# A two-layer attention kernel: the residual x is added in columns, ahead of the second layer's output, instead of in rows behind it

## The edit

x is now loaded in columns (`xT_groups`), one group at a time, into `y` under the name `x_again`, at the boundary of the layers. GpSimd adds it to `x1T` once the group's x1 has been split for the second layer (`add_x`): for groups 0, 1 and 2 between its `keep_lo` of blocks 6, 10 and 14 of layer 0's last group, for group 3 behind them. Each load waits for the addition before it, since there is one buffer. In layer 1 the row loads, `add_rows` and the waits for a store ahead of a load are gone; the moments and the normalisation read the transposed rows in PSUM, and the moments, the normalisation and the stores of groups 0 and 1 each stand one tile earlier. TensorE waits for the normalisation, not for the addition, before it writes `first_pair` again.

```diff
@@ -147,6 +147,9 @@
 
             return last_y if g == GROUPS - 1 else y
 
+
+        x_again = y.rearrange("p k (h n) -> p (k h) n", h=2)
+
         def ring_block(jj, part):
             return ring[:, jj % RING, part].rearrange("p (k n) -> p k n", k=GROUP)
 
...
@@ -189,7 +191,7 @@
         adj_rows = adj.rearrange("(i t c) b -> t i c b", i=BANDS, c=BAND)
         xT_parts = xT.rearrange("(c p) (i n) -> i p c n", p=P, i=BANDS)
         x_hl_parts = x_hl.rearrange("p h c (t i n) -> p h c i t n", i=BANDS, n=BAND)
-        x_groups = x.rearrange("(i g k c) d -> g i c k d", i=BANDS, g=GROUPS, k=GROUP)
+        xT_groups = xT.rearrange("(c p) (i g n) -> g c p i n", p=P, i=BANDS, g=GROUPS)
         out_groups = out.rearrange("(i g k c) d -> g i c k d", i=BANDS, g=GROUPS, k=GROUP)
 
         def band(of, i):
...
@@ -234,24 +236,16 @@
                                      scratch[n % SLOTS, i].rearrange("(b c) n -> c b n", b=BANDS)[:, at])\
                             .then_inc(banded[n % SLOTS], DMA)
 
-            def load_rows(g, pair):
-                to = rows_of(g)[:, 2 * pair:2 * pair + 2]
-                loaded = last_loaded if g == GROUPS - 1 else row_loaded
-                for i in range(BANDS):
-                    sp.dma_start(band(to, i), x_groups[g, i, :, 2 * pair:2 * pair + 2]).then_inc(loaded[pair], DMA)
+            def load_x_again(g):
+                sp.wait_ge(x_added, CC * g)
+                for c in range(CC):
+                    sp.dma_start(x_again[:, c * BANDS:(c + 1) * BANDS], xT_groups[g, c]).then_inc(x_came, DMA)
 
             def store(g, pair):
                 of = rows_of(g)[:, 2 * pair:2 * pair + 2]
                 sp.wait_ge(normed, g * GROUP + 2 * pair + 2)
                 for i in range(BANDS):
                     sp.dma_start(out_groups[g, i, :, 2 * pair:2 * pair + 2], band(of, i)).then_inc(stored[pair], DMA)
-
-            def replace_rows(g):
-                for pair in range(2):
-                    store(g, pair)
-                for pair in range(2):
-                    sp.wait_ge(stored[pair], BANDS * DMA * (g + 1))
-                    load_rows(g + 1, pair)
 
             load_qk(0, 0)
             load_x(0)
...
@@ -275,14 +269,11 @@
                     load_adj(n + SLOTS)
                 if n == TILES - 1:
                     sp.wait_ge(bv_made, 1)
+                    for g in range(GROUPS):
+                        load_x_again(g)
+                if n > TILES + 2 * GROUP and n % GROUP == 2:
                     for pair in range(2):
-                        load_rows(0, pair)
-                if n == TILES + 2 * GROUP + 3:
-                    replace_rows(0)
-                if n == TILES + 3 * GROUP + 3:
-                    replace_rows(1)
-                    for pair in range(2):
-                        load_rows(GROUPS - 1, pair)
+                        store((n - TILES) // GROUP - 2, pair)
             for pair in range(2):
                 store(GROUPS - 2, pair)
             store(GROUPS - 1, 0)
...
@@ -317,6 +308,18 @@
                 pool.wait_ge(eps_added, 2 * g + pair + 1)
                 pool.tensor_tensor(inv_std[:, at], var_eps[:, at], minus_half[:, at], ALU.pow).then_inc(std_made, 1)
 
+            def add_x(g):
+
+                if g < GROUPS - 1:
+                    pool.wait_ge(x1_lo, g + 1)
+                else:
+                    pool.wait_ge(x1_last_lo, CC)
+                pool.wait_ge(x_came, CC * DMA * (g + 1))
+                for c in range(CC):
+                    at = x1T[:, c, g * BANK:(g + 1) * BANK].rearrange("p (t i n) -> p t i n", t=GROUP, i=BANDS)
+                    pool.tensor_tensor(at, at, x_again[:, c * BANDS:(c + 1) * BANDS].rearrange("p i (t n) -> p t i n", t=GROUP),
+                                       ALU.add).then_inc(x_added, 1)
+
             split_x(2)
             pool.wait_ge(consts_made, 4)
             for layer in range(LAYERS):
...
@@ -324,15 +327,19 @@
                 for t in range(LAG, TILES):
                     for k in range(QUARTER):
                         keep_lo(j0 + (t - LAG) * QUARTER + k)
-                    if layer and t >= 2 * GROUP + 2 and t % GROUP == 2:
-                        inverse_std((t - 2 * GROUP - 2) // GROUP, 0)
-                        inverse_std((t - 2 * GROUP - 2) // GROUP, 1)
+                    if layer and t > 2 * GROUP and t % GROUP == 1:
+                        inverse_std(t // GROUP - 2, 0)
+                        inverse_std(t // GROUP - 2, 1)
                 for jj in range(j0 + (TILES - LAG) * QUARTER, j0 + GROUPS * BLOCKS):
                     if not by_dve(jj):
                         keep_lo(jj)
+                    if layer == 0 and jj >= j0 + (GROUPS - 1) * BLOCKS + 6 and jj % GROUP == 2:
+                        add_x(jj % BLOCKS // GROUP - 1)
                     if layer and jj == j0 + (GROUPS - 1) * BLOCKS + 10:
                         inverse_std(GROUPS - 2, 0)
                         inverse_std(GROUPS - 2, 1)
+                if layer == 0:
+                    add_x(GROUPS - 1)
             for pair in range(2):
                 inverse_std(GROUPS - 1, pair)
 
...
@@ -722,28 +729,23 @@
                         dve.wait_ge(last_mixed, cc + 1)
                     if gg < GROUPS:
                         dve.wait_ge(r_kept, 2 * gg + cc + 1)
+                    else:
+                        dve.wait_ge(x_added, CC * (gg - GROUPS + 1))
                     nc.vector.scalar_tensor_tensor(x1T[:, cc, at], z_ps[:, cc, :], 0.0, x1T[:, cc, at],
                                                    ALU.max, ALU.add).then_inc(z_kept, 1)
 
-            def add_rows(g, pair):
-                dve.wait_ge(y_turned, 2 * g + pair + 1)
-                if g < GROUPS - 1:
-                    dve.wait_ge(row_loaded[pair], BANDS * DMA * (g + 1))
-                else:
-                    dve.wait_ge(last_loaded[pair], BANDS * DMA)
-                at = rows_of(g)[:, 2 * pair:2 * pair + 2]
-                nc.vector.tensor_tensor(at, first_pair[:, pair, :].rearrange("p (k c) -> p k c", k=2), at, ALU.add)\
-                    .then_inc(y_added, 1)
-
             def moments(g, k):
-                dve.wait_ge(y_added, 2 * g + k // 2 + 1)
-                nc.vector.bn_stats(stats[:, k], rows_of(g)[:, k]).then_inc(stats_made, 1)
+                dve.wait_ge(y_turned, 2 * g + k // 2 + 1)
+                nc.vector.bn_stats(stats[:, k], first_pair[:, k // 2, k % 2 * D:(k % 2 + 1) * D]).then_inc(stats_made, 1)
                 dve.wait_ge(stats_made, g * GROUP + k + 1)
                 nc.vector.bn_aggr(mean_var[:, k], stats[:, k]).then_inc(moments_made, 1)
 
             def normalize(g, k):
                 dve.wait_ge(std_made, 2 * g + k // 2 + 1)
-                nc.vector.tensor_scalar(rows_of(g)[:, k], rows_of(g)[:, k], mean_var[:, k, 0:1], inv_std[:, k:k + 1],
+                if 0 < g < GROUPS - 1:
+                    dve.wait_ge(stored[k // 2], BANDS * DMA * g)
+                nc.vector.tensor_scalar(rows_of(g)[:, k], first_pair[:, k // 2, k % 2 * D:(k % 2 + 1) * D],
+                                        mean_var[:, k, 0:1], inv_std[:, k:k + 1],
                                         ALU.subtract, ALU.mult).then_inc(normed, 1)
 
             def find_max(n):
...
@@ -765,12 +767,9 @@
                 if layer and t > 2 * GROUP:
                     g, step = (t - 2 * GROUP - 1) // GROUP, t % GROUP
                     if step == 1:
-                        add_rows(g, 0)
-                        add_rows(g, 1)
-                    if step == 2:
                         for k in range(GROUP):
                             moments(g, k)
-                    if step == 3:
+                    if step == 2:
                         for k in range(GROUP):
                             normalize(g, k)
                 finish(n)
...
@@ -870,9 +869,7 @@
             keep_z(LAYERS * GROUPS - 2)
             turn_tile(ALL - 1)
             j0 = BLOCKS * (LAYERS * GROUPS - 1)
-            add_rows(GROUPS - 2, 0)
             keep_lo(j0 + 1)
-            add_rows(GROUPS - 2, 1)
             for k in range(GROUP):
                 keep_lo(j0 + 2 * k + 3)
                 moments(GROUPS - 2, k)
...
@@ -882,10 +879,8 @@
                 normalize(GROUPS - 2, k)
             keep_lo(j0 + BLOCKS - 1)
             keep_z(LAYERS * GROUPS - 1)
-            for pair in range(2):
-                add_rows(GROUPS - 1, pair)
-                for k in (2 * pair, 2 * pair + 1):
-                    moments(GROUPS - 1, k)
+            for k in range(GROUP):
+                moments(GROUPS - 1, k)
             for k in range(GROUP):
                 normalize(GROUPS - 1, k)
 
...
@@ -1057,13 +1052,15 @@
                 if layer and t % GROUP == 1 and t > 2 * GROUP:
                     pe.wait_ge(z_kept, 2 * (n // GROUP - 1))
                     pe.wait_ge(q_lo, 2 * min(n // GROUP + 1, LAYERS * GROUPS))
+                    if t // GROUP > 2:
```

(12 more changed lines are left out.)

## What the kernel has to compute

```python
def _layer(x, adj, wq, bq, wk, bk, wv, bv, scale):
    q, k, v = x @ wq.T + bq, x @ wk.T + bk, x @ wv.T + bv
    att = softmax(q @ k.T * scale) + adj
    return relu(att @ v)

x1 = _layer(x, adj, ...layer 0...) + (x @ wres.T + bres)
x2 = _layer(x1, adj, ...layer 1...) + x1
out = layernorm(x + x2)          # over the 256 features, no gain or offset
```

## The kernel as it stood

| | |
|---|---|
| time, median of 3 runs | 473.61 us (472.79 to 475.95) |
| the profiled execution's own time; its span | 473.67 us; 471.9 us |
| granted TensorE clock, mean | 0.986 of full speed |
| TensorE busy | 440.6 us, 93% of the span |
| VectorE busy | 353.8 us, 75% |
| ScalarE busy | 257.7 us, 55% |
| GpSimd busy | 159.7 us, 34% |
| chain that ended last | TensorE 59%, VectorE 15%, DMA 8%, ScalarE 6%, SyncE issuing 5% |

### Profiler output for the unedited kernel

One profiled execution on the slowest core, in us unless ns is written; L12 is line 12 of the kernel. 1 busy time (PEld: TensorE's weight loads), 2 busy tenths in 40 slices (PEclk: granted clock), 3 DMA queues, 4 the chain that ended last, 5 costly groups with the idle time before them and its releaser, 6 DMA issues.

```text
span 471.9 us, 6279 instructions
## 1 busy us (share of the span) xinstructions
PE 440.6 (93%) x2084; PEld 364.9 (77%) x2084; DVE 353.8 (75%) x630; ACT 257.7 (55%) x400; POOL 159.7 (34%) x140
## 2 busy tenths in 40 slices
PE   7999989999999999998999977799999999988991
PEld 6788778888888888886888866588888888866781
DVE  3656989777588678899437897677799889699754
ACT  5456547576354765664416555466655665373530
POOL 2100001363244444583510000443446344465551
PEclk9999989999999999999999999899999999999997
DMA  8909888888589798893001887888879876985012
GB/s 280 235 28 239 225 242 229 244 236 215 156 227 238 204 232 226 251 217 79 1 0 48 241 237 215 244 248 235 242 236 251 245 185 177 240 241 170 30 33 56
DMA packets 43711, 89.36 MB, mean 189 GB/s; under 512 B 9500, under 2 KB 15520, under 8 KB 39584
## 3 DMA queue, kind: packets, MB, share of 16 engines
q1 hardware_dynamic: 42464, 88.38, 69.2%
q10 hardware_dynamic: 1152, 0.60, 0.5%
q0 software_dynamic: 64, 0.00, 0.0%
HBM read 63.25 MB, written 25.69 MB: 188 GB/s over the span
## 4 chain that ended last, share of the span: by engine, by line
PE 59%; DVE 15%; DMA 8%; ACT 6%; SPq 5%; issue 3%; POOL 2%; POOLq 0%; DVEq 0%; ACTq 0%
PE psum L1010 27%; PE psum L990 24%; DVE chunk_max L648 4%; PE psum L960 4%; DMA band_scratch<-mix 3%; DVE mix L678 3%; ACT probs L437 3%; PE psum L970 2%; ACT bands L446 2%; DMA turned<-x_columns 2%; POOL ring L310 2%; DVE turned L705 2%; DMA mix<-adj 1%; SPq L233 1%; PE psum L1029 1%
## 5 line engine op out<-in xcount | busy, mean ns | idle before, releaser
L310 POOL TENSOR_TENSOR ring<-turned,ring 128x512 fp32r<-128x512 f32 x112 | 146.7, 1338 | 284.1 <-ACT ring L428 284.1
L990 PE MATMUL psum<-x_hl,q_hl 128*128 128x512 f32 x768 | 182.1, 393 | 10.2 <-ACT probs L437 10.0
L1010 PE MATMUL psum<-ring,v_hl 128*128 128x512 f32 x744 | 177.9, 394 | 6.4 <-ACT ring L428 5.4
L990 PEld LDWEIGHTS psum<-x_hl,q_hl 128*128 128x128 f32 x768 | 144.0, 189 | 41.6 <-issue 11.9
L1010 PEld LDWEIGHTS psum<-ring,v_hl 128*128 128x128 f32 x744 | 139.3, 189 | 40.6 <-issue 5.5
L437 ACT ACTIVATE probs<-psum,exp_bias 128x2048 f32<-128x2048 f32 x32 | 63.1, 1971 | 93.7 <-DVE exp_bias L658 93.6
L648 DVE TENSOR_REDUCE chunk_max<-psum 128x1 f32<-128x512 f32 x128 | 81.6, 679 | 13.4 <-PE psum L990 13.2
L428 ACT ACTIVATE ring<-turned 128x512 fp32r<-128x512 f32 x128 | 72.3, 623 | 29.5 <-PE psum L1010 17.6
L446 ACT ACTIVATE bands<-mix 32x512 f32<-32x512 f32 x120 | 75.4, 629 | 23.1 <-DVE mix L678 20.8
L678 DVE SCALAR_TENSOR_TENSOR mix<-probs,inv_sum,mix 128x512 f32<-128x512 f32 x120 | 82.2, 748 | 2.0 <-DMA mix<-adj 1.0
L705 DVE STREAM_TRANSPOSE turned<-bands 128x512 f32<-128x512 f32 x120 | 74.5, 678 | 8.4 <-issue 7.4
(11 more groups left out here) (77 smaller groups left out, 214.8 us busy)
## 6 DMA issues: line engine op xcount, KB each, us to landing
mix<-adj SPq DMA_DIRECT2D x128, 256.0 KB, 5.5
band_scratch<-mix SPq DMA_DIRECT2D x60, 192.0 KB, 4.1
bands<-band_scratch SPq DMA_DIRECT2D x60, 192.0 KB, 2.8
band_scratch<-mix SPq DMA_DIRECT2D x60, 128.0 KB, 3.9
bands<-band_scratch SPq DMA_DIRECT2D x60, 128.0 KB, 2.7
band_scratch<-mix SPq DMA_DIRECT2D x60, 64.0 KB, 3.6
bands<-band_scratch SPq DMA_DIRECT2D x60, 64.0 KB, 2.7
turned<-x_columns SPq DMA_DIRECT2D x4, 512.0 KB, 7.3
```

Source lines behind the costliest of these rows:

```text
L310: pool.tensor_tensor(ring_block(jj, 1), turned_block(jj), ring_block(jj, 0).bitcast(F32), ALU.subtract).then_inc(pool_lo, 1)
L990: ins = nc.tensor.matmul(psum[:, c, :], q_hl[:, gg % 2, a, jc, t * P:(t + 1) * P], x_hl[:, b, jc, c * BANK:(c + 1) * BANK], start=(i == 0 ...
L1010: ins = nc.tensor.matmul(z_ps[:, cc, :], v_hl[:, a, j, cc * P:(cc + 1) * P], ring[:, jj % RING, b], start=(j == 0 and b == 0 and a == 0), ...
```

## Expected

TensorE was taken to set the time in layer 1's steady part, standing still only where another engine's lag reaches it; 2.0 + 0.4 + 1.4 + 0.5 - 0.5 = 3.8 us gained gave 469.8 us, range 466.8 to 473.0 us.

## Measured

Change in run time: -1.5%.

The changed kernel takes 466.74 us (median of 4 runs, 465.16 to 467.70) against 473.25 us for the kernel before (median of 4 runs, 472.79 to 475.95): a ratio of 0.9854, 95% interval 0.9817 to 0.9891, so faster by 6.5 us or 1.5%. The profiled execution took 466.4 us with a span of 464.6 us (before: 473.67 and 471.9 us).

What follows compares the result with a forecast made beforehand.

Steps and rivals of the forecast that it cites:

- a wait of 5.44 us: Sync queue behind tile 27 in layer 1: said to wait 5.44 us for a store before issuing the next row loads.
- the second wait of TensorE: Layer 1, further on from the sync queue's lag: TensorE loses 0.84 us, of which perhaps half (0.4 us) comes back.
- the first wait: Layer 1, after VectorE's transposes of tile 28 stand still: TensorE loses 1.99 us, all expected back.
- The charge at the layer boundary: Boundary of the layers: 0.5 us charged for a late load of group 1 and VectorE slowed beside GpSimd.
- The tail: End of the kernel: two additions are chain links of 0.70 and 0.68 us; removing them gives back 1.4 us.
- The addition ahead of the last group's first low part: Layer 1, last group: the preceding group's addition stands before VectorE's first low part; removing it gains 0.5 us.
- VectorE's other additions: Layer 1's remaining additions: they lie beside ScalarE's exponential, so removing them gives nothing.

## Afterwards

### Why it was faster than predicted

**The cause.** The main part of the 6.5 us is a standstill of the sync queue that the change removes. In the kernel before, SyncE stored a finished group of rows behind tile 27, waited until the store had landed (from 391.55 us, when the last store was issued, to 394.62 us it issued nothing), issued eight loads of rows until 398.3 us, and only then spread tile 28. VectorE's transposes of that tile stood idle for 4.31 us, and TensorE's matmuls between 408 and 435 us took 4.64 us longer than after (2.15, 0.11 and 2.38 us). With only this wait and these loads taken from the kernel before, and every operation of VectorE left in its place, the first and the last of these stretches of TensorE's work took 5.44 and 11.34 us, as in the changed kernel (5.44 and 11.36; before 7.59 and 13.74), and the time fell to 0.9847 of the kernel before. With the store, the wait and the loads put back into their place in the changed kernel, whose rows need no addition, the time went from 0.9854 to 0.9945 of the kernel before, 4.3 us; with the loads left out again, and the wait kept, it was 0.9847. The page "DMA: Bandwidth & Descriptors" of the Trainium skill (section "Anatomy of one DMA — SWDGE (gpsimd) path") says that a semaphore wait takes place on the issuing sequencer, ahead of the dispatch; the 3.07 us without an issue in SyncE's timeline agree. The prediction read a wait of 5.44 us; that was the time from the issue of one store to its landing, during the first part of which SyncE was still issuing.

**The step that failed: the second wait of TensorE.** The prediction named this cause and expected the first wait, 1.99 us, back in full; the gain was 2.15 us. Of the second, 0.84 us of idle time, it took half, 0.4 us, without a reason for the half. The gain was 2.38 us. Two things were missed. The second wait is no other event: the same delay went on through VectorE's queue (its bias for the exponential of tile 31 was ready 3.44 us after that tile's scores, instead of 1.40 us) and through the load of `adj` of tile 31, for which ScalarE waited 1.80 us, until that exponential began 3.83 us after its scores instead of 1.43 us. Without the wait and the loads neither held it back; what either would have cost alone is not shown. And the idle time in front of a row is not the whole loss. Behind the exponential TensorE went at the pace of GpSimd, which splits off the low parts of the mix, 6.65 us for four blocks, and a TensorE that is fed slowly counts as busy: 20 matmuls in 5.85 us where 24 take 5.60 us undisturbed. The distance between two points of TensorE's work, beside the same distance elsewhere in the trace, would have shown it: the eight mix blocks ahead of the transposes of layer 0's last tile took 11.35 us in the same trace, and those of layer 1 took 13.74 us.

**The charge at the layer boundary.** The prediction charged 0.5 us for GpSimd's additions. The loss was nil: TensorE is 0.97 us later than before when the boundary's mix ends and the scores begin (237.25 against 236.28 us), as it was at the scores of the second tile in layer 1 (0.96 us) and nearly so already at 78 us (0.87 us), long before the first addition. The first two pairs of additions were dearer than priced, 3.00 us instead of 2.6 (the last two took 2.53 and 2.54 us), the loads of groups 1 and 2 did come late, by 1.0 us each, and VectorE's eight low parts in that stretch took 1416 ns on average instead of 1087. TensorE's matmuls nevertheless ran through it without idle time. That VectorE and GpSimd slow each other here agrees with the page "GPSIMD Engine Reference" of the Trainium skill (section "1. Specifications"), which says that they share their interfaces to SBUF when VectorE reads two inputs from it.

**The tail.** Predicted 1.4 us for two additions, measured 1.57 us from the last transposes to the last normalisation (5.37 to 3.80 us), and 1.62 us when the additions were put back. Moments cost the same from PSUM, 410 ns against 406 to 412 from SBUF. A normalisation costs more: 539 ns against 402 in the last group. "VectorE: DVE Perf Modes" of the Trainium skill (section "Why PSUM operands drop a tier") says that a PSUM operand in float32 leaves VectorE at its base rate; the trace agrees in direction, and since the last two normalisations alone stand at the end of the chain, little came of it: 0.99 us for the two, against 0.73 before. The addition ahead of the last group's first low part was priced right: 0.5 us, and the stretch from the transposes of the last tile to those of the last columns became 0.52 us shorter (26.00 to 25.48 us), while it kept 25.97 us in the kernel that has the additions and only lacks the standstill, and took 25.48 us in the changed kernel with only the last group's additions put back.

**VectorE's other additions.** They were said to be worth nothing, since they lie beside ScalarE's exponential. That holds: between 321 and 407 us, where the first group's additions fell away and its moments and normalisation moved a tile earlier, TensorE gained 0.08 us.

**The sum.** Predicted 2.0 + 0.4 + 1.4 + 0.5 - 0.5 = 3.8 us; by the two traces, from 321 us on, 2.15 + 0.11 + 2.38 + 0.52 + 1.72 + 0.08 = 6.96 us. The second wait (2.0 us short) and the boundary (0.5 us) make most of the difference. By the times, which gave 6.5 us, the parts of this sum beside the standstill are not resolved. The 0.96 us lost before 254 us and the 1.30 us won between 254 and 321 us are not the change: 0.87 us of the first are there before any changed instruction has run, and the stretch from 254 to 321 us took 65.9 to 68.6 us in the traces of the other kernels, 66.2 and 68.6 us in two that have the boundary of before. The two longest of these, 68.5 and 68.6 us, are traces in which two and three groups of 24 matmuls took 7.3 to 7.7 us instead of some 5.7, each behind a wait of 1.5 us or more and with a granted clock of 0.55 to 0.66 in a stretch of 3 us; the others have one such group, of 7.1 to 7.4 us.

### What to carry to other kernels

A queue that issues in order passes each of its waits on to everything behind it, so look for the transfers that a wait holds back, and price the wait by when they are needed, not by its own length: the wait alone cost 1.24 us in the trace and nothing that the times resolve, and with eight loads behind it 4.3 us were lost. Price a stall by the distance between two points of the limiting engine's work, compared with the same work undisturbed; the idle time in front of its rows shows only a part where the engine is fed slowly afterwards. Before moving a load out of the way, look at when its data is used: one tile later, it stalled VectorE for 10.10 us.

### What the runs showed of the hardware

TensorE's granted clock fell after some of these waits, and the price of a wait rose with it. With the standstill put back, TensorE waited 1.97 us, and then the clock was 0.59 in the stretch of 417 to 420 us and 0.84 in the next one; the 24 score matmuls took 7.15 us where they took 5.44 us after:

```profile
414.00:417.00 3.00, 1.03 (x5) 0.56 (x4) 2.65 (x7) 2.06 (x2) 0.00 (x0) 1.00 0.60 176
417.00:420.00 3.00, 3.00 (x10) 2.38 (x9) 2.21 (x4) 2.59 (x5) 0.00 (x0) 0.59 0.83 260
420.00:423.00 3.00, 3.00 (x12) 2.39 (x12) 2.70 (x5) 2.13 (x4) 2.36 (x2) 0.84 0.96 217
```

(The columns are the stretch, its length, the busy time of TensorE, its weight loads, VectorE, ScalarE and GpSimd, the granted clock, the DMA share and GB/s.) A mean of 0.59 lies between full speed, 2.4 GHz, and the lower level of 1.2 GHz. In the trace of the kernel before the same wait of 1.99 us was followed by a clock of 1.00, and behind the 6.17 us that TensorE waited with the rows loaded a tile later the clock was 0.50 from 414 to 417 us. So a wait can cost more than itself in some executions; how often it did in the timed runs is not shown. In the execution above, one of the slower two of its six runs (473.54 us), the stretch from 408.81 to 436.85 us took 5.80 us longer than after, and 1.71 us of that are these scores.
